# Expert outputs with tokens on partitions, two-column sums of squares, and squares and scaling on ScalarE

## The diff under test

Expert outputs now use `kept` as the stationary operand, one expert at a time, each in a bank of its own, so they come with tokens on partitions; the copy and the transpose are gone. The sums of squares use the squares as the stationary operand against two columns (one for the shared expert) and come with tokens on partitions too. The shared output, its square and the first expert's output, square and cross product are taken before the second expert's output is there; the squares of the shared and the first output are taken by ScalarE (with a sum over the row), as is the scaling of the second output by its weight. The root of the second expert's sum is taken on its own (`last_time`), after the first rescaling. The multiplication of the hidden units by both masks stays on VectorE. `SIGNALS` and the strings of `ORDER` are rewritten for the new steps, with some steps of other blocks in another order; the counts in `KEEP_WARM` are the same.

```diff
@@ -316,7 +314,7 @@
 
                 def time(source, done, src, dst):
                     pool.wait_ge(ev[source][s], nth(n, source))
-                    pool.tensor_tensor(sm[s][:, dst], sm[s][:, src], half.to_broadcast([128, 3]), ALU.pow)\
+                    pool.tensor_tensor(sm[s][:, dst], sm[s][:, src], half.to_broadcast([128, src.stop - src.start]), ALU.pow)\
                         .then_inc(ev[done][s], 1)
 
                 def rescale(k):
...
@@ -467,19 +466,22 @@
                     act.activation(sh[s][:, 256:384], sh[s][:, 128:256], ACT.Square)
                     act.activation(squares[s], hid[s], ACT.Square).then_inc(ev["square"][s], 1)
 
-                def sums_out():
-                    act.wait_ge(ev["sums"][s], nth(n, "sums"))
-                    act.activation(sumsT[s], b[s][0][:, 0:128], ACT.Copy).then_inc(ev["sumsT"][s], 1)
-
-                def outputs_out():
-                    act.wait_ge(ev["outs"][s], nth(n, "outs"))
-                    act.activation(outsT[s], b[s][1][:, 0:2 * D], ACT.Copy).then_inc(ev["outsT"][s], 1)
+                def square_of(name, place, at, done):
+                    act.wait_ge(ev[name][s], nth(n, name))
+                    act.activation((z, junk)[place][s][:, :], oe[s][:, D * place:D * place + D], ACT.Square,
+                                   accum_out=sm[s][:, at:at + 1]).then_inc(ev[done][s], 1)
+
+                def scale_last():
+                    act.wait_ge(ev["placed"][s], nth(n, "placed"))
+                    act.activation(yy[s][:, :], oe[s][:, 2 * D:3 * D], ACT.Copy, scale=sm[s][:, 27:28])\
+                        .then_inc(ev["scaled"][s], 1)
 
                 def time_part():
 
                     act.wait_ge(ev["time"][s], nth(n, "time"))
+                    act.wait_ge(ev["sides"][s], nth(n, "sides"))
                     for j in range(2):
-                        ins = act.activation(tw[s][:, D * j:D * j + D], b[s][0][:, 256 + D * j:256 + D * j + D], ACT.Copy,
+                        ins = act.activation(tw[s][:, D * j:D * j + D], b[s][2][:, 256 + D * j:256 + D * j + D], ACT.Copy,
                                              scale=sm[s][:, 3 + j:4 + j])
                     ins.then_inc(ev["time_part"][s], 1)
 
@@ -706,46 +708,44 @@
                 def norms():
                     dve.wait_ge(ev["norms"][s], nth(n, "norms"))
                     for j in range(2):
-                        dve.tensor_tensor_reduce(out=junk[s][:, NE * j + 32:NE * j + 32 + NE].rearrange("p (j m) -> p j m", j=4),
-                                                 in0=b[s][0][:, 0:128].rearrange("p (j x) -> p j x", j=4)[:, :, 0:4],
-                                                 in1=mk[s][:, NE * j:NE * j + NE].rearrange("p (j m) -> p j m", j=4),
-                                                 scale=1.0, scalar=0.0,
+                        dve.tensor_tensor_reduce(out=kept_norms[s][:, NE * j:NE * j + NE], in0=b[s][0][:, 0:NE],
+                                                 in1=mk[s][:, NE * j:NE * j + NE], scale=1.0, scalar=0.0,
                                                  op0=ALU.mult, op1=ALU.add, accum_out=sm[s][:, j:j + 1])
-                    link(dve.tensor_copy(sm[s][:, 2:3], b[s][0][:, 4:5]))
+                    link(dve.tensor_copy(sm[s][:, 2:3], b[s][0][:, NE:NE + 1]))
                     dve.tensor_scalar(sm[s][:, 12:15], sm[s][:, 0:3], 1.0, None, ALU.add).then_inc(ev["time_in"][s], 1)
 
-                def square_of(j):
-                    return dve.tensor_tensor_reduce(out=(junk[s][:, :], z[s][:, :], yy[s][:, :])[j],
-                                                    in0=oe[s][:, D * j:D * j + D], in1=oe[s][:, D * j:D * j + D],
-                                                    scale=1.0, scalar=0.0, op0=ALU.mult, op1=ALU.add,
-                                                    accum_out=sm[s][:, 6 + j:7 + j])
 
                 def shared_output():
                     dve.wait_ge(ev["time_part"][s], nth(n, "time_part"))
-                    link(dve.scalar_tensor_tensor(oe[s][:, 2 * D:3 * D], w(2, "s2t"), sm[s][:, 5:6], b[s][0][:, 128:256],
-                                                  ALU.mult, ALU.add))
-                    square_of(2)
-
-                def outputs():
-                    dve.wait_ge(ev["experts"][s], nth(n, "experts"))
-                    link(dve.tensor_tensor(oe[s][:, 0:2 * D], b[s][1][:, 2 * D:4 * D], tw[s], ALU.add))
-                    square_of(0)
-                    square_of(1).then_inc(ev["otime_in"][s], 1)
-                    for k, (i, j) in enumerate(((0, 1), (0, 2), (1, 2))):
-                        at = 36 + k
-                        ins = dve.tensor_tensor_reduce(out=crossed[s][:, D * k + 1:D * k + D], in0=oe[s][:, D * i + 1:D * i + D],
-                                                       in1=oe[s][:, D * j + 1:D * j + D], scale=1.0, scalar=0.0,
-                                                       op0=ALU.mult, op1=ALU.add, accum_out=sm[s][:, at:at + 1])
-                    link(ins)
+                    dve.scalar_tensor_tensor(oe[s][:, D:2 * D], w(2, "s2t"), sm[s][:, 5:6], b[s][2][:, 128:256],
+                                             ALU.mult, ALU.add).then_inc(ev["shared_oe"][s], 1)
+
+                def add_time_part(j):
+                    dve.wait_ge(ev["outs"][s], nth(n, "outs", j))
+                    return dve.tensor_tensor(oe[s][:, 2 * D * j:2 * D * j + D], b[s][1 + 2 * j][:, 0:D],
+                                             tw[s][:, D * j:D * j + D], ALU.add).then_inc(ev["oe"][s], 1)
+
+                def cross(i, j, at):
+                    return dve.tensor_tensor_reduce(out=crossed[s][:, (at - 36) * D + 1:(at - 36) * D + D],
+                                                    in0=oe[s][:, D * i + 1:D * i + D], in1=oe[s][:, D * j + 1:D * j + D],
+                                                    scale=1.0, scalar=0.0, op0=ALU.mult, op1=ALU.add,
+                                                    accum_out=sm[s][:, at:at + 1])
+
+                def first_output():
+                    add_time_part(0)
+                    dve.wait_ge(ev["oe"][s], nth(n, "oe", 0))
+                    link(cross(0, 1, 37))
 
 
 
 
 
                 w1, w2, w1_twice, one_w1w1, one_w2w2, w2_twice = (sm[s][:, c:c + 1] for c in (26, 27, 28, 29, 30, 45))
-                t1, t2, t3 = (sm[s][:, c:c + 1] for c in (9, 10, 11))
+                t1, t3, t2 = (sm[s][:, c:c + 1] for c in (9, 10, 11))
                 r1, r2, r3 = (sm[s][:, c:c + 1] for c in (31, 32, 33))
-                p23, c2, c3, q23, half_sum = (sm[s][:, c:c + 1] for c in (41, 42, 43, 44, 47))
+                x12, x13, x23 = (sm[s][:, c:c + 1] for c in (36, 37, 38))
+                w1t1_one, w1x12, c2, c3, half_sum = (sm[s][:, c:c + 1] for c in (39, 40, 42, 43, 47))
+                p23, w2r1_twice = (sm[s][:, c:c + 1] for c in (41, 44))
 
                 def weight_terms():
                     dve.tensor_scalar(w1_twice, w1, 2.0, None, ALU.mult)
@@ -757,29 +757,42 @@
                     dve.wait_ge(ev["otime"][s], nth(n, "otime"))
                     dve.tensor_scalar(sm[s][:, 34:35], t1, w1_twice, one_w1w1, ALU.mult, ALU.add)\
                         .then_inc(ev["inner"][s], 1)
-                    dve.tensor_scalar(p23, t2, t3, sm[s][:, 38:39], ALU.mult, ALU.subtract)
-                    link(dve.scalar_tensor_tensor(sm[s][:, 39:41], sm[s][:, 10:12], t1, sm[s][:, 36:38],
-                                                  ALU.mult, ALU.subtract))
-                    dve.scalar_tensor_tensor(q23, p23, 0.0, w2_twice, ALU.max, ALU.mult)
-                    link(dve.scalar_tensor_tensor(sm[s][:, 42:44], sm[s][:, 39:41], w1, sm[s][:, 10:12],
-                                                  ALU.mult, ALU.add))
-                    dve.scalar_tensor_tensor(sm[s][:, 42:44], sm[s][:, 42:44], 0.0, sm[s][:, 45:47], ALU.max, ALU.mult)
-                    link(dve.tensor_copy(oe[s].rearrange("p (j d) -> p j d", j=3)[:, :, 0], sm[s][:, 9:12]))
+                    link(dve.tensor_scalar(c3, t1, t3, x13, ALU.mult, ALU.subtract))
+                    dve.tensor_scalar(w1t1_one, t1, w1, 1.0, ALU.mult, ALU.add)
+                    link(dve.tensor_scalar(c3, c3, w1, t3, ALU.mult, ALU.add))
+                    dve.tensor_scalar(c3, c3, 0.0, 2.0, ALU.max, ALU.mult)
+                    link(dve.tensor_copy(oe[s][:, 0:2 * D].rearrange("p (j d) -> p j d", j=2)[:, :, 0], sm[s][:, 9:11]))
+                    link(dve.scalar_tensor_tensor(z[s][:, :], oe[s][:, 0:D], w1, k32("origin"), ALU.mult, ALU.add))
+
+                def last_output():
+                    add_time_part(1)
+                    dve.wait_ge(ev["oe"][s], nth(n, "oe", 1))
+                    dve.tensor_tensor_reduce(out=yy[s][:, :], in0=oe[s][:, 2 * D:3 * D], in1=oe[s][:, 2 * D:3 * D],
+                                             scale=1.0, scalar=0.0, op0=ALU.mult, op1=ALU.add,
```

(126 more changed lines are left out.)

## The computation

```python
def _time(space):                       # first coordinate of a point
    return sqrt(clip(sum(space * space) + 1, 1e-6))
def _llinear(x, W, b):
    s = x @ W.T + b
    return concatenate([_time(s), s])
def _lmlp(x, W1, b1, W3, b3, W2, b2):   # one expert
    s = silu(_llinear(x, W1, b1)[1:]) * _llinear(x, W3, b3)[1:]
    return _llinear(concatenate([_time(s), s]), W2, b2)
def _lresnet(x, y, w):
    z = x + w * y
    inner = -z[:1] ** 2 + sum(z[1:] ** 2)
    return z / sqrt(clip(-inner, 1e-6))

y = (1, 0, ..., 0)
for each of the token's two experts, in order of index:   # softmax gate, top 2
    y = _lresnet(y, _lmlp(x, *expert), weight)
out = _lresnet(y, _lmlp(x, *shared), 1.0)
```

## Where the time went without the edit

| | before |
|---|---|
| time, median of 3 runs | 143.15 us (142.54 to 143.21) |
| profiled execution, its own time | 143.15 us |
| span of its slowest core | 141.3 us |
| TensorE busy (matmuls) | 121.5 us, 86% |
| VectorE busy | 93.2 us, 66% |
| ScalarE busy | 71.6 us, 51% |
| GpSimd busy | 21.0 us, 15% |
| chain that ended last | PE 52%, DVE 18%, ACT 13%, issue 7%, POOL 5% |
| 54 to 66 us: TensorE busy, clock | 11.72 of 12.00 us, 1.00 |
| 66 to 74 us: TensorE busy, clock | 6.50 of 8.00 us, 1.00 |
| 74 to 82 us: TensorE busy, clock | 6.67 of 8.00 us, 0.79 |

### Its profile

The page is one execution under the profiler, slowest core; times in us unless marked ns, Lnnn a source line. Parts: engine busy times, 40 slices in busy tenths (PEclk is TensorE's granted clock), DMA queues, the critical chain, the costliest instruction groups (busy, mean ns, idle before and its releaser), DMA issues.

```text
span 141.3 us, 2813 instructions; the slowest of 8 cores (138.4 to 141.3 us)
## 1 busy us (share of the span) xinstructions
PE 121.5 (86%) x1064; PEld 89.3 (63%) x1068; DVE 93.2 (66%) x317; ACT 71.6 (51%) x218; POOL 21.0 (15%) x40
## 2 busy tenths in 40 slices
PE   6499879997998999998966999988997797996980
PEld 2182448864775699986833346555886695994950
DVE  3643996589925468928898998792679965423412
ACT  3030578537984799443332108574499998202010
POOL 3309100110001100002364310001100002020101
PEclk9999999999999999999999699999999999999999
DMA  4999999960000000000000000000000000000000
GB/s 117 219 259 268 373 307 309 294 162 5 0 0 5 0 0 0 5 0 0 0 2 0 0 5 0 0 0 5 0 0 2 0 7 0 0 5 0 19 0 19
DMA packets 2845, 8.43 MB, mean 60 GB/s; under 512 B 320, under 2 KB 1584, under 8 KB 2480
## 3 DMA queue, kind: packets, MB, share of 16 engines
q1 hardware_dynamic: 2832, 8.26, 20.5%
HBM read 7.73 MB, written 0.13 MB: 56 GB/s over the span
## 4 chain that ended last, share of the span: by engine, by line
PE 52%; DVE 18%; ACT 13%; issue 7%; POOL 5%; DMA 2%; POOLq 0%; DVEq 0%
ACT big L431 6%; PE banks L1039 5%; PE banks L884 4%; PE banks L953 4%; PE banks L943 4%; DVE big L626 3%; DVE top L625 3%; PE banks L915 3%; PE banks L1173 3%; PE banks L1146 3%; PE banks L1086 2%; PE banks L1110 2%; POOL rstd L315 2%; DMA first<-x_dram 2%; PE banks L969 2%
## 5 line engine op out<-in xcount | busy, mean ns | idle before, releaser
L315 POOL TENSOR_TENSOR rstd<-variance,powers 128x1 f32<-128x1 f32 x14 | 7.8, 556 | 87.6 <-DVE variance L583 85.4
L953 PE MATMUL banks<-first,big 128*128 128x128 f32 (+1 forms) x96 | 14.0, 280 | 2.1 <-ACT big L396 1.6
L403 ACT ACTIVATE big<-banks 128x512 f32<-128x512 f32 (+1 forms) x24 | 13.4, 601 | 2.5 <-PE banks L953 2.4
L953 PEld LDWEIGHTS banks<-first,big 128*128 128x128 f32 (+1 forms) x96 | 10.4, 140 | 6.6 <-ACT big L396 3.3
L625 DVE TENSOR_REDUCE top<-banks 128x4 f32<-128x512 f32 (+1 forms) x18 | 12.1, 672 | 3.3 <-PE banks L943 3.3
L626 DVE TENSOR_TENSOR big<-banks,top 128x512 f32<-128x512 f32 (+1 forms) x18 | 12.2, 680 | 0.6
L431 ACT ACTIVATE big<-banks,top 128x120 f32<-128x120 f32 x32 | 11.6, 468 | 0.0
L431 ACT ACTIVATION_READ_ACCUMULATOR big<-banks,top 128x1 f32 x32 | 9.5, 316 | 0.0
L396 ACT ACTIVATE big<-banks,top 128x128 f32<-128x128 f32 (+1 forms) x24 | 6.8, 372 | 5.0 <-DVE top L623 5.0
L884 PE MATMUL banks<-zeros 128*128 128x512 bf16 x25 | 7.9, 440 | 1.6 <-DVE variance L581 1.3
L1173 PE MATMUL banks<-big,weights 128*128 128x128 f32 x64 | 8.3, 283 | 0.8 <-DVE big L822 0.8
(11 more groups left out here) (215 smaller groups left out, 273.2 us busy)
## 6 DMA issues: line engine op xcount, KB each, us to landing
weights<-weights_dram SPq DMA_DIRECT2D x1, 1801.0 KB, 14.2
weights<-weights_dram SPq DMA_DIRECT2D x1, 1410.0 KB, 22.5
weights<-weights_dram SPq DMA_DIRECT2D x2, 512.0 KB, 16.8
weights<-weights_dram SPq DMA_DIRECT2D x1, 768.0 KB, 10.0
const<-c_dram SPq DMA_DIRECT2D x1, 512.0 KB, 15.5
weights<-weights_dram SPq DMA_DIRECT2D x1, 449.5 KB, 6.1
row_parts<-dense_part_ SPq DMA_DIRECT2D x3, 128.2 KB, 18.3
weights<-weights_dram SPq DMA_DIRECT2D x1, 259.0 KB, 15.7
```

What stands on the lines that cost most here:

```text
L315: pool.tensor_tensor(rstd[s][:, :], var[s][:, :], minus_half, ALU.pow).then_inc(ev[f"rstd{k}"][s], 1)
L403: act.activation(probs[s][0:keys, 4 * T * g:4 * T * g + 4 * T], b[s][g][0:keys, :], ACT.Exp, scale=scale)\
L953: last = pe.transpose(b[s][g][0:keys, T * j:T * j + T], shifted[s][:, at:at + keys], ident)
```

## On the chip

Slower: a run takes 0.68% more time than it did.

The changed kernel takes 143.83 us (median of 5 runs, 143.52 to 143.96) against 143.15 us before: the ratio is 1.0068, with a 95% interval of 1.0038 to 1.0099. It is 0.7% slower (0.4 to 1.0%), not 2% faster; the time lies outside the predicted range.

A forecast was written before the change was run, and what follows sets the result against it. TensorE was taken to bound the kernel until 71.7 us, then a ScalarE, VectorE and GpSimd chain. Last expert matmul about 73, second stream done about 77.5 instead of 81.4; smaller half counted, about 3 us: 140.2 us, range 137.8 to 142.6.

The forecast's parts named there:

- the tail behind the last expert matmul: Second stream's remaining add, square, root, two rescalings and end after TensorE's last expert matmul: an estimated 4.5 us.
- the unlikely case: Ends slower, about 144.5 us: square loading costs twice, clock falls in gaps, ScalarE squares queue; over 0.5% slower, chance 0.08.
- The price of loading the squares as weights: TensorE, ahead of the tail: nine sums about 2.0 us against 1.0; less the transposes, about 1.8 in all.
- The first stream's head start: End of the expert block: first stream about 2 us earlier, second done at about 77.5 instead of 81.4.
- half of it: Second layer shares engines between the streams, so the smaller half of the gain was counted: about 3 us.
- One part named as a risk: ScalarE's accumulating squares stand in line with its table load; one of three conditions together giving about 144.5 us.

## Review

### Why the prediction was wrong

The prediction was 140.2 us, in a range of 137.8 to 142.6; the changed kernel took 143.83, against 143.15 before. Two steps of it failed: TensorE's clock was taken to stay at full speed, and the tail behind the last expert matmul was taken to be 4.5 us long. Below, a flip is TensorE's transpose of a stream's normalised input, which opens a block; the stretch runs from the first stream's flip ahead of the experts to the second stream's flip one block behind them, on core 4 where no other is named.

**The main cause of the slower time: TensorE's clock fell behind the two-column sums.** The prediction counted the added matmuls at the rate of a full clock, and named a fall of the clock only for gaps in TensorE's work, as one part of the unlikely case. There was no gap. The changed kernel gives TensorE sixteen instructions of two columns each (eight matmuls), 1.92 us; 0.8 to 1.4 us after the last of them the granted clock goes to 0.50, which is 1.2 in place of 2.4 GHz, for 3.4 us in the midst of the expert matmuls, on all eight cores of the profiled execution. What shows it is a kernel that differs only in running those sums against 128 columns, with 126 of no use: its sums take 2.02 us, its clock doesn't fall in the block on any core, its stretch is 55.40 us in place of 56.93, and it takes 142.12 us, 1.71 less than the changed kernel. That the clock alone makes the difference shows in a kernel with two-column sums and six VectorE steps per stream left out: on the one core that kept full clock the stretch was 54.48 us, on the seven others 56.1; with 128 columns and the same steps left out it was 54.48 too.

So the change without this one effect is 0.77% faster than the kernel before, but not by its new expert block. At full clock the stretch is still 55.40 us, against 55.20 before; the gain lies ahead of the experts, which are reached at 44.03 us in the mean of the cores, against 45.15. The prediction had nothing on that part, and no run isolates what shortened it. The kernel before had its fall of the clock too, as long, but at 77 to 81 us on its slowest core, among matmuls on zeros that only fill TensorE's time and on masks. What it cost there isn't shown: on core 4 VectorE and GpSimd carry the chain of waits during the fall, on the slowest core the chain passes over these matmuls.

**The price of loading the squares as weights was nearly right.** It was put at 1.8 us for both streams ahead of the tail. With full clock (the sums against 128 columns) the last expert matmul ends 27.3 us after the first stream's flip ahead of the experts, against 25.3 before: 2.0 more. The new sums of one stream take 2.00 us, as predicted; the old ones took 0.77 and not 1.0, as their two rows overlap. The Trainium skill ("TensorE: Matmul & The Clock Gate", section on LDWEIGHTS) says that the time to load weights goes by their columns. The trace agrees: with 128 columns of weights sixteen instructions took 1.92 us against two running columns and 2.02 against 128, and in the kernel before, with 32 columns of weights, 0.64.

**The tail was taken for a chain of single latencies; VectorE was nearly full there.** The prediction put the second stream's end 4.5 us after the last expert matmul in place of 9.7, a gain of 5.2. It came 8.2 us after it, a gain of 1.5, with full clock as well; to the stream's next flip it went from 12.4 to 10.0 us. For the size of the miss this counts for more than the clock: 3.7 us against 1.5. The step that failed took single lengths from the rows, as if VectorE stood free. It didn't: it was busy for 11.15 of the 12.36 us behind the last expert matmul before, and for 8.42 of 9.96 after. It has new one-column steps, each waiting for the one before it, and between the second stream's steps it has to finish the first stream's output, statistics, normalisation, keys and gate, which take 2.5 of the 8.2 us on the chain of waits of the slowest core. Six of the one-column steps per stream, 2.2 us in all, were left out in a kernel that was else the changed one: 142.80 us, 1.03 less. With 128 columns and the steps left out it was 140.99, 1.13 less than with 128 columns alone, and then the chain of waits lies on TensorE on all cores. So the steps explain about 1 of the missing 3.7 us; the first stream's share is read from the chain, and no run took it away. The Trainium skill ("VectorE: DVE Perf Modes", section on the TRN2 errata) says that VectorE's instructions on operands in SBUF take longer by a fixed cost each, and not by a factor. The trace agrees: a step on one column took 0.14 to 0.27 us, one on 128 columns 0.28 to 0.35.

**The first stream's head start was counted as if it grew.** Its end was to come 2 us earlier. Counted from its flip ahead of the experts, it came 2.4 us later and its next flip 3.2 us later, 1.5 of that by the clock. Its attention therefore stands closer to the second stream's, and the 1.06 us by which the second stream's flip was late behind the experts became 1.73 us one block further. With full clock that flip was 0.46 us early, and one block further 0.20 late: of a gain behind the experts nothing was left, where the prediction let half of it reach the end. The total shows 0.68, since the changed kernel reached the experts 0.9 us sooner in the mean of the cores.

One part named as a risk was none. Squares with a row sum are cheaper on ScalarE than on VectorE: put back on VectorE, beside the 128 columns, they made it 142.52 us, 0.40 slower. And token-major sums aren't shown to be a loss as such: put back to selectors, a copy and a transpose, within the rest of the change, they made it 146.43 us. There the copy held up ScalarE's line, and TensorE waited 1.72 us for the silu of the second stream, so that run prices the old form in this order of steps only.

### What to carry to other kernels

A matmul that loads full weights to run two columns keeps TensorE busy in the profile and can still be followed by half clock; read the granted clock behind such a group, and try more running columns, which cost 0.1 us in 1.9 here. When a change shortens a chain at the end of a block, add up what the engine of that chain has to do for the other stream in the same time before counting single latencies. And split a total by landmarks before crediting it to the change: here 3.4 us of half clock in required matmuls cost 1.5 us of the stretch, while a start 0.9 us earlier hid a part of it.

### What was not expected of the hardware

The busy share doesn't tell a two-column matmul from a full one: TensorE stood at 2.00 of 2.00 us busy, and its weight loads at 1.91 and 2.00, in the four microseconds up to the fall, both in the kernel whose clock fell and, in the same part of the block, in the one whose clock didn't. Two-column sums alone don't decide it: the second stream's sums, also against two columns and 1.92 us long, were followed by no fall on any core. And one core of the kernel without the six steps, with two-column sums like the others, kept full clock throughout the block: there the second stream's flip behind the experts came after 36.3 us, against 38.0 on the other seven. What sets the fall apart in these cases stays open.
